# A two-layer language-model tower: experts dispatched for three and a half sequences in two groups, each with a DRAM region per expert

### What is the reference?

```python
x_norm = _layernorm(x, ln_g, ln_b)
xf = x_norm.reshape(B * S, D)                  # 4 * 512 tokens, D = 128
probs = jax.nn.softmax(xf @ gate_w, axis=-1)   # E = 8 experts
dispatch_w, expert_idx = jax.lax.top_k(probs, TOP_K)   # TOP_K = 2
combine = jnp.sum(jax.nn.one_hot(expert_idx, E) * dispatch_w[..., None], axis=1)
out = jnp.zeros_like(xf)
for e in range(E):
    h = jax.nn.gelu(xf @ w1[e] + b1[e], approximate=False)    # 128 -> 512
    y = h @ w2[e] + b2[e]                                     # 512 -> 128
    out = out + combine[:, e:e + 1] * y
return x + out.reshape(B, S, D)

# and around it
h = tok(x)
h = h + attn0(_layernorm(h))     # qkv_w, then ln_g, ln_b and out_w inside
h = h + ffn0(_layernorm(h))
h = h + attn1(_layernorm(h))
h = h + ffn1(_layernorm(h))      # the experts above
```

### What was edited?

Sequences 0 to 2 become one dispatched group, and the first half of sequence 3 (256 tokens) a second one; the dense experts take the other 256 tokens. The first group has 31 tiles of 128 rows and the second 11, where three groups of 15 stood. Each expert has a region of its own in a group's DRAM buffer, large enough for all the group's tokens, so a row's place depends on its rank within the expert alone, and each sequence scatters as soon as it is routed. A section Z, once per group, works out how many tiles each expert has, and for every tile its expert and the address of its first row; SyncE loads each tile from the address in a register. The dense experts' weights come in a ring of three buffers, and SyncE too follows an ORDER of its own. In ORDER all K turns now stand behind the second attention of all sequences.

Norms are folded: the first attention's input is centred through its weight (mean matrix times weight), the division by the deviation follows on the product, and TensorE makes the transposed embeddings by a matmul. Likewise the norm inside the first attention goes through `wo0` and its bias. Smaller norms merge into the following sum.

```diff
-SPARSE = B - 1
-TILES = (2 * S - E) // P + E
+HALF = T // 2
+LEAD = 3
+CHUNKS = (LEAD * T, (B - LEAD - 1) * T + HALF)
+CAP = tuple(n * P for n in CHUNKS)
+NT = tuple((2 * n * P - E) // P + E for n in CHUNKS)
+BATCHES = [(g, j, min(T, NT[g] - j)) for g in range(2) for j in range(0, NT[g], T)]
+OF_TILE = [(g, j) for g in range(2) for j in range(NT[g])]
+PART = (T, T, T, HALF)
+OWN = 20
+WAYS = 3
...
-    xs, ys = ([nc.dram_tensor(name + str(b), (TILES * P, D), F32, kind="Internal").ap() for b in range(SPARSE)]
-              for name in ("dealt", "experts_out"))
+    xs = [nc.dram_tensor("dealt%d" % g, (E * CAP[g], D), F32, kind="Internal").ap() for g in range(2)]
+    ys = [nc.dram_tensor("experts_out%d" % g, (NT[g] * P, D), F32, kind="Internal").ap() for g in range(2)]
...
+            def section_X(q, ph):
+                g, j, m = BATCHES[q]
+                for b in range(LEAD * g, LAST[g] + 1):
+                    sp.wait_ge(s_deal[b], 16 * 2 * PART[b])
+                wait(sp, "Z.dve.oi", g)
...
+                for t in range(j, j + m):
+                    at = sp.value_load(off[g][0:1, t:t + 1], min_val=0, max_val=E * CAP[g] - P)
+                    sp.dma_start(tiles(g, t, 1)[:, 0, :], xs[g][bass.ds(at, P), :]).then_inc(s_xg[q], 16)
+
+            def section_L(n, ph):
+                g, j = OF_TILE[n]
+                wait(sp, "Z.dve.ei", g)
+                e = sp.value_load(eid[g][0:1, j:j + 1], min_val=0, max_val=E - 1)
+                wait(sp, "K.pe.up", n - WAYS)
+                sp.dma_start(w1s[n % WAYS][:], a["ew1"].rearrange("p e f -> p (e f)")[:, bass.ds(e * FF, FF)])\
+                  .then_inc(s_w1s[n % WAYS], 16)
+                wait(sp, "K.pe2.down", n - WAYS)
+                sp.dma_start(w2s[n % WAYS][:], a["ew2"].rearrange("p e f -> p (e f)")[:, bass.ds(e * FF, FF)])\
+                  .then_inc(s_w2s[n % WAYS], 16)
+
+            def section_W(q, ph):
+                g, j, m = BATCHES[q]
+                wait(sp, "K.dve2.y", NT[0] * g + j + m - 1)
+                sp.dma_start(ys[g][j * P:(j + m) * P].rearrange("(j p) d -> p j d", p=P), tiles(g, j, m))\
+                  .then_inc(s_ys[g], 16)
+
+            def section_V(e, ph):
+                wait(sp, "H.pe.w2", B - 1)
+                wait(sp, "J.pe.up1", e - WAYS)
+                wait(sp, "J.pe2.down", e - WAYS)
+                for k, src in enumerate((a["ew1"], a["ew2"])):
+                    sp.dma_start(jw[e % WAYS][:, k, :], src[:, e, :]).then_inc(s_jw[e % WAYS], 16)
...
             def section_Y(b, ph):
                 if ph == 0:
-                    pool.wait_ge(s_ys[b], 16)
+                    g = b // LEAD
+                    wait(pool, "Z.dve.pi", g)
+                    pool.wait_ge(s_ys[g], 16 * sum(x[0] == g for x in BATCHES))
+                    wait(pool, "C.pe.kv", B - 1)
                     wait(pool, "Y.dve.b3", b - 1)
...
+            pe.matmul(bank[5][:, 0:3 * D], mean[:], wqkv0[:], start=True, stop=True).then_inc(s_fold, 1)
...
+                    pe.matmul(p3[:], wtok1[:], eT1[i][:], start=True, stop=False)
+                    wait(pe, "T.act.eT2", b)
+                    did(pe.matmul(p3[:], wtok2[:], eT2[i][:], start=False, stop=True), "T.pe.xT", b)
...
-                    normalise("E", b, res, mv_e, rstd_e, res)
-                    wait(dve, "E.dve.x3", b)
-                    did(dve.tensor_tensor(res[:], res[:], lnw[:, 0, :].unsqueeze(1).to_broadcast([P, T, D]), ALU.mult),
-                        "E.dve.g", b)
-                    wait(dve, "E.dve.g", b)
+                    wait(dve, "E.pool.rstd", b)
                     wait(dve, "D.pool.hb", b)
-                    did(dve.tensor_tensor(hb, hb, res[:], ALU.add), "E.dve.h", b)
+                    for t in range(T):
+                        wait(dve, "E.dve.g%d" % t, b)
+                        ht_ = h[:, b * T + t, :]
+                        did(dve.scalar_tensor_tensor(ht_, res[:, t, :], rstd_e[:, t:t + 1], ht_, ALU.mult, ALU.add),
+                            "E.dve.h%d" % t, b)
...
 ORDER, TensorE, around the end of the second attention (after)
+        "G14.5 Q0.0 G14.4 G13.8 G15.4 K0.1 G14.8 K1.1 G15.8 Q1.0 Q2.0 Q3.0 K0.3 K2.1 K1.3 I2.11 I3.3 K3.1 K2.3 "
+        "I3.5 K3.3 K4.1 J0.0 Q4.0 R3.1 I3.9 K4.3 K5.1 K6.1 J1.0 K5.3 K7.1 I3.11 K6.3 K7.3 K8.1 Q5.0 Q6.0 Q7.0 "
...
+        "K38.3 K39.1 K40.1 K39.3 K41.1 J5.0 K40.3 J6.0 K41.3 J5.2 J7.0 J6.2 J7.2"),
```

More of the change, by code:

```diff
@@ L27 @@
 LN_MERGE = 0.03
-SPARSE = B - 1
-TILES = (2 * S - E) // P + E
+HALF = T // 2
[6 more added lines that the diff above has]
+PART = (T, T, T, HALF)
+LAST = (LEAD - 1, B - 1)
+OWN = 20
+WAYS = 3
 LN_INV_MAX = 18.420680743952367
 STEPS = {
[L38 to L42, removed]
+    "T.dve": ["prod", "sum", "bias", "max", "sub", "den", "rden", "alpha", "scaled"],
+    "T.act": ["exp", "eT1", "eT2", "xT", "h"],
+    "T.pe": ["tr1", "tr2", "xT", "h"],
+    "A.dve": ["st%d" % t for t in range(T)] + ["mv%d" % t for t in range(T)] + ["eps"] + ["qkv%d" % t for t in range(T)],
     "A.pool": ["rstd", "hb"],
-    "A.pe": ["tr"] + ["qkv%d" % t for t in range(T)],
-    "A.act": ["xT"],
+    "A.pe": ["qkv%d" % t for t in range(T)],
     "B.act": ["sq", "ln", "rn", "qn", "tq", "uu", "lnu", "kabs", "qt", "tanh", "sin", "cos"],
@@ L53 @@
     "O.act": ["oT"],
-    "O.dve": ["st%d" % t for t in range(T)] + ["mv%d" % t for t in range(T)] + ["eps"] + ["x%d" % t for t in range(T)] + ["h"],
+    "O.dve": ["st%d" % t for t in range(T)] + ["mv%d" % t for t in range(T)] + ["eps"] + ["h%d" % t for t in range(T)],
     "O.pool": ["rstd"],
@@ L66 @@
     "E.dve": ["res"] + ["st%d" % t for t in range(T)] + ["mv%d" % t for t in range(T)] + ["eps"]
-    + ["x%d" % t for t in range(T)] + ["g", "h"],
+    + ["g%d" % t for t in range(T)] + ["h%d" % t for t in range(T)],
     "E.pool": ["rstd"],
@@ L93 @@
     "G.dve2": ["h"],
-    "I.dve": ["st%d" % t for t in range(T)] + ["mv%d" % t for t in range(T)] + ["ve", "vv"] + ["x%d" % t for t in range(T)]
-    + ["y%d" % t for t in range(T)] + ["h", "max", "sub", "den", "rden", "p"] + ["top%d" % t for t in range(T)]
+    "I.dve": ["st%d" % t for t in range(T)] + ["mv%d" % t for t in range(T)] + ["ve", "vv"] + ["y%d" % t for t in range(T)]
+    + ["s1", "s2"] + ["x%d" % t for t in range(T)] + ["max", "sub", "den", "rden", "p"] + ["top%d" % t for t in range(T)]
     + ["at%d" % t for t in range(T)] + ["is0", "is1", "c0", "c1", "c"],
@@ L100 @@
     "I.dve2": ["h"],
-    "R.dve": ["m"] + ["c%d" % t for t in range(T)] + ["gt", "nt", "in", "ex", "pb", "pos", "pk", "pr", "pi",
-                                                       "ej", "er", "em", "ei", "w"],
+    "R.dve": ["m", "w"] + ["c%d" % t for t in range(T)] + ["rk", "at", "pk", "pr", "pi"],
+    "Z.dve": ["gt", "nt", "in", "ej", "er", "em", "ei", "en", "eb", "ed", "eo", "el", "oi", "ex", "pos", "pk", "pr", "pi"],
     "R.pe": ["cnt"],
@@ L259, in lm_tower @@
         ss = [take([P, PAIRS, P]) for i in range(2)]
-        xg = take([P, TILES, D])
+        xg0 = take([P, OWN, D])
         hid = [take([P, S]) for i in range(2)]
-        rt = few("rt", [P, 8, T, E])
+        rt = few("rt", [P, 6, T, E])
         cmb = [few("cmb%d" % i, [P, T, E]) for i in range(B)]
-        posi = [few("posi%d" % i, [P, 2, T], I32) for i in range(2)]
-        eid = [few("eid%d" % i, [P, TILES], I32) for i in range(2)]
-        wts = [few("wts%d" % i, [P, T, 2]) for i in range(2)]
-        posf = few("posf", [P, 2, T])
-        before = few("before", [P, T + 1, E])
+        posi = [few("posi%d" % i, [P, 2, CHUNKS[i]], I32) for i in range(2)]
+        goal = [few("goal%d" % i, [P, 2, T], I32) for i in range(B)]
+        spot = few("spot", [P, T, E])
+        spots = few("spots", [P, 2, T, E])
+        spotf = few("spotf", [P, 2, T])
+        off = [few("off%d" % i, [P, NT[i]], I32) for i in range(2)]
+        eid = [few("eid%d" % i, [P, NT[i]], I32) for i in range(2)]
+        wts = [few("wts%d" % i, [P, n, 2]) for i, n in enumerate((LEAD * T, (B - LEAD) * T))]
+        isx = few("isx", [P, 2, LEAD * T, E])
+        rm = few("rm", [P, T, E])
+        ranks = few("ranks", [P, LEAD * T, E])
+        pos = few("pos", [P, LEAD * T, E])
+        pk = few("pk", [P, 2, LEAD * T, E])
+        posf = few("posf", [P, 2, LEAD * T])
+        before = few("before", [P, LEAD * T + 1, E])
+        over = few("over", [P, E, LEAD * T])
         ntile = few("ntile", [P, 3, E])
-        first = few("first", [P, T, E])
-        ej = few("ej", [P, TILES, E])
-        ejr = few("ejr", [P, 2, TILES])
+        ej = few("ej", [P, NT[0], E])
+        ejr = few("ejr", [P, 5, NT[0]])
+        ejn = few("ejn", [P, NT[0], E])
         w1s = [sb("w1s%d" % i, [P, FF]) for i in range(3)]
         w2s = [sb("w2s%d" % i, [P, FF]) for i in range(3)]
-        yg = sb("yg", [P, 2, T, D])
         la = sb("la", [P, PAIRS, S])
@@ L315, in lm_tower @@
         xb, res = xn_d, xn_d
-        xn_i = [sb("xn_i%d" % i, [P, T, D]) for i in range(2)]
```

(221 more changed lines are left out.)

307 lines of the change are left out of this document (134 added, 173 removed), and 95 rows, old and new, of tables (GROUPS, ORDER).

### What did one profiled run look like?

How to read it: one execution, slowest core, us unless ns; L and a number is a source line. 1 busy time by engine, 2 the same in 40 slices (tenths; PEclk the granted TensorE clock), 3 DMA queues, 4 the chain that set the end, 5 groups by cost and what they waited for, 6 DMA issues and landing times.

```text
span 469.9 us, 9043 instructions
## 1 busy us (share of the span) xinstructions
PE 414.3 (88%) x3033; PEld 322.7 (69%) x3033; DVE 288.5 (61%) x907; ACT 239.1 (51%) x474; POOL 128.3 (27%) x129
## 2 busy tenths in 40 slices
PE   2435659886999999999999999999999899999996
PEld 1433548555457864689998658898768797987866
DVE  1368897888999969954667683815894144031204
ACT  1113746481677344535586735256793547544151
POOL 6760311352040211540200772111260510000060
PEclk9997596999999999999999999999999999999999
DMA  5993000000000000172453389426343945340311
GB/s 153 366 370 160 2 0 1 1 2 0 2 0 1 1 2 0 35 225 67 136 187 97 113 249 414 136 62 207 104 132 93 285 132 160 107 120 22 85 46 45
DMA packets 34149, 50.78 MB, mean 108 GB/s; under 512 B 4649, under 2 KB 19760, under 8 KB 33464
## 3 DMA queue, kind: packets, MB, share of 16 engines
q1 hardware_dynamic: 31512, 41.02, 27.1%
q0 software_dynamic: 2304, 4.99, 3.6%
q10 hardware_dynamic: 288, 4.19, 2.2%
HBM read 41.68 MB, written 8.52 MB: 107 GB/s over the span
## 4 chain that ended last, share of the span: by engine, by line
PE 60%; DVE 16%; issue 7%; DMA 6%; ACT 5%; POOL 5%; SPq 0%; DVEq 0%; ACTq 0%; POOLq 0%
PE bank L839 8%; PE bank L832 7%; PE bank L999 7%; PE bank L991 6%; PE bank L877 3%; POOL yg L681 3%; PE bank L871 2%; PE bank L890 2%; PE bank L862 2%; PE bank L906 2%; DVE lb L1463 2%; PE bank L929 2%; PE bank L914 2%; PE bank L922 2%; DMA yg<-experts_out,arena 2%
## 5 line engine op out<-in xcount | busy, mean ns | idle before, releaser
L1202 ACT ACTIVATE arena<-bank,arena 128x128 f32<-128x128 f32 x180 | 51.1, 370 | 43.0 <-PE bank L991 42.5
L991 PE MATMUL bank<-arena,w1s 128*128 128x128 f32 x360 | 47.7, 277 | 1.6 <-DMA w1s<-in_ew 1.6
L999 PE MATMUL bank<-w2s,arena 128*128 128x128 f32 x360 | 47.2, 277 | 0.6 <-DVE h L1489 0.6
L999 PEld LDWEIGHTS bank<-w2s,arena 128*128 128x128 f32 x360 | 43.7, 192 | 4.9 <-issue 3.7
L991 PEld LDWEIGHTS bank<-arena,w1s 128*128 128x128 f32 x360 | 43.6, 192 | 3.0 <-issue 2.8
L681 POOL DMA_INDIRECT yg<-experts_out,arena x24 | 23.0, 958 | 79.9 <-DMA experts_out<-arena 73.4
L670 POOL DMA_INDIRECT dealt<-xn_i,arena x24 | 27.8, 1159 | 30.6 <-DVE arena L1603 16.5
L1617 DVE COPY arena<-bank 128x128 f32<-128x128 f32 x45 | 12.3, 287 | 37.0 <-PE bank L999 37.0
L1014 ACT ACT_TABLE_LOAD x24 | 30.8, 1283 | 1.2 <-PEq L1711 0.8
L877 PE MATMUL bank<-xT_f,wq 128*128 128x512 f32 x64 | 28.7, 597 | 0.6 <-DVE lb L1470 0.6
L832 PE MATMUL bank<-xT_i,big 128*128 128x512 f32 x64 | 28.7, 594 | 0.0
(11 more groups left out here) (240 smaller groups left out, 952.6 us busy)
## 6 DMA issues: line engine op xcount, KB each, us to landing
w1s<-in_ew SPq DMA_DIRECT2D x45, 256.0 KB, 3.3
w2s<-in_ew SPq DMA_DIRECT2D x45, 256.0 KB, 3.2
big<-in_tv SPq DMA_DIRECT2D x2, 2048.0 KB
big<-in_ew ACTq DMA_DIRECT2D x2, 2048.0 KB, 15.1
dealt<-lb SPq DMA_DIRECT2D x3, 960.0 KB, 8.9
arena<-dealt SPq DMA_DIRECT2D x3, 960.0 KB, 5.8
experts_out<-arena SPq DMA_DIRECT2D x3, 960.0 KB, 5.2
wq<-in_wq SPq DMA_DIRECT2D x1, 1024.0 KB, 18.2
```

The lines of the kernel that those rows point to most:

```text
L991: last = pe.matmul(p[:, c * P:(c + 1) * P], w1s[n % 3][:, c * P:(c + 1) * P], xg[:, j, :], start=True, stop=True)
L999: last = pe.matmul(p[:, 0:D], hid[n % 2][:, c * P:(c + 1) * P], w2s[n % 3][:, c * D:(c + 1) * D], start=(c == 0), stop=(c == FC - 1))
L1202: last = act.activation(hid[n % 2][:, c * P:(c + 1) * P], of("K.up", n)[:, c * P:(c + 1) * P], ACT.Gelu, bias=eb1[:].rearrange("p e c -> p ...
```

### How long did it take before?

| what | before |
|---|---|
| time, median of 3 | 474.24 us (470.18 to 474.31) |
| the profiled execution: its own time / span in the trace | 471.65 us / 469.9 us |
| TensorE busy | 414.3 us, 88% of the span |
| VectorE busy | 288.5 us, 61% |
| ScalarE busy | 239.1 us, 51% |
| GpSimd busy | 128.3 us, 27% |
| DMA | 50.78 MB, mean 108 GB/s |

### What was expected?

TensorE was taken to bound the kernel from the eleventh slice to the next to last. 35.6 + 6 - 5 - 8 - 3 - 6 = about 20 us net, about 25 with VectorE work gone: 448 us from 474, range 430 to 465.

### Faster or slower?

Slower: a run takes 0.94% more time than it did.

The changed kernel took 476.71 us (median; 474.43 to 479.64), the kernel before 471.92 us in the same sessions: a ratio of 1.0094, 95% interval 1.0067 to 1.0122. It is slower by just under 1%. The profiled execution of after took 479.4 us, with a span of 477.4 us in the trace; it is one of the slower ones.

A forecast was written before the change was run, and what follows sets the result against it.

The forecast's parts named there:

- 3 us of stalls in the one stretch of tiles: Dispatched tiles in one stretch, each with 512 KB of weights, about 240 GB/s and more: 3 us of stalls given back.
- the strongest way to the other side: Tiles run at the pace of weight loads and issues: 3 us each instead of 2.1, 38 us back, about 480; slower 0.08.
- the middle case: Whole kernel: time within 1% of the kernel before, chance 0.05.
- 35.6 us of TensorE work to be removed: Dense experts and dispatched tiles: 29.3 and 6.3 us of TensorE work taken away, all on the path.
- The dense half: Dense experts of the last sequence, 256 tokens instead of 512: half of 58.6 us goes, 29.3 us.
- 6.3 us: Dispatched tiles: 42 instead of 45 at 2.1 us each remove this much TensorE work.
- The 6 us that the forecast did have for the end: Kernel end: the second group's store, gathers and sum partly stand alone, 6 us given back.
- 6 - 5 = 1: Early slices: folded norms bring 6 us back; added transposed embedding matmuls, against the transposes they replace, cost 5 us.
- the filling lost beside the attention: All 42 tiles come after every sequence's attention and no longer fill gaps beside it: 8 us given back.
- The 5 us more: VectorE: small copies and half the output sums gone raise the net gain from about 20 to about 25 us.

### Why was the prediction wrong?

The forecast was 448 us, range 430 to 465, from 474; measured were 476.7 us against 471.9 us before.

The main cause is that the 42 dispatched tiles now run in one stretch with little other TensorE work beside them but the halved dense experts, and there they run at the pace at which SyncE's queue brings their weights. With the weight reloads taken away, and nothing else, the kernel took 451.9 us instead of 476.7, 24.8 us less. In its trace the tiles end 25.5 us sooner, TensorE's idle time in their stretch falls from 26.9 to 11.1 us, and the tiles' own matmuls take 6.7 us less, at a mean granted clock of 0.96 instead of 0.93.

Point by point:

- The estimate of 3 us of stalls in the one stretch of tiles is the step that failed. It compared the bytes that the tiles need, about 240 GB/s and more, with the best slice of the trace, 414 GB/s, and saw room. TensorE waited 18.3 us for weights there. The bytes did not set the pace: with up to four tiles' rows in one load from a fixed place, the same bytes went through 16.4 us sooner, at 222 instead of 203 GB/s. What limits is the in-order queue that issues the loads, and the loop of three buffers. In the trace of the changed kernel a tile's two weight loads take 1.59 us of that queue and its row load, by an address in a register, 1.10 us: 113 us of the 155 us in which the tiles' loads are issued, before any wait. With the rows in one load the kernel took 461.6 us; with a fourth weight buffer 468.5 us; with half the bytes in each weight load, which also made each issue longer, 472.9 us. Each takes back a part; how they add up was not run. Before, the same three buffers and the same queue cost TensorE 1.6 us of waiting in all; there attention and dense matmuls stood between the tiles.
- The forecast had named this as the strongest way to the other side: 3 us a tile, about 480 us, in a case to which it gave 0.08. (Its own 38 us, added to 448, would make 486.) The trace shows (149.0 - 31.3)/42 = 2.8 us a tile, with the dense experts taken off, and the kernel took 476.7 us: slower by just under 1%, so in the middle case, to which the forecast gave 0.05.
- Of the 35.6 us of TensorE work to be removed 24.2 came: 153.5 us in the experts' groups became 129.3. The dense half went as forecast (58.6 to 31.3 us). The dispatched tiles did not shrink by 6.3 us but grew by 3.1, from 2.11 to 2.33 us a tile, with the clock at half in five places behind waits; without reloading a tile took 91.3/42 = 2.17 us. The 2.33 us are those of one execution: in the one profiled with two gather buffers, with equal waits for weights, a tile took 2.25 us.
- A second term was missing: the gathers and sums of the first group, 16 us a sequence in a single buffer, 47 us for three. They start only when that group's last results are stored, and their output stores stand in SyncE's queue before the last dense weights. With a second buffer alone the kernel took 470.4 us, and on top of no reloading 446.6 instead of 451.9 us: 5 to 6 us either way. The 6 us that the forecast did have for the end, the second group's store, gathers and sum, held roughly: 8.5 us pass after TensorE's last matmul, where 3.9 did before.
- The early part gained more than forecast. The second attention's first product of queries and keys starts at 137.9 instead of 147.3 us, before either kernel has run an expert tile: 8 to 10 us by this and the matmuls around it, where 6 - 5 = 1 had been forecast. Which of the folded norms, or of the turns moved in ORDER, brought it was not run.
- For the filling lost beside the attention 8 us had been forecast; TensorE's idle time between 111 and 312.6 us rose from 4.9 to 10.3 us. The 5 us more that the forecast took for work gone from VectorE had no row behind it.

With the weight reloads and the single gather buffer taken away, the kernel took 446.6 us: these two are 30.1 us together. That this is close to the forecast of 448 us is in part luck: that kernel leaves out the loading which the forecast had counted in, and the early part had gained some 8 us more than forecast.

### What carries over to other kernels?

In this kernel, work that streams its operands was better left among work that doesn't. Before such work is gathered into one stretch, its pace is to be priced by the queue that issues its loads (time for each issue with its register reads, times the number of issues, plus the wait, issue and landing of the buffer loop), not only by bytes against the best rate seen. A grouping that turns one large load into many register-addressed ones pays for each in the same queue, here 0.49 us of kernel time for each issue on average. Look also at what stands behind a waiting store in an in-order queue. And gaps cost twice where the clock falls behind them.

### What did the runs show of the hardware that was not expected?

Halving a weight load from 256 KB on 128 partitions to 128 KB on 64 shortened its landing only from 3.4 to 2.8 us, and made its issue longer: the median issue held SyncE's queue for 0.47 us (first matrix) and 0.54 us (second) instead of 0.34. A load from an address in a register held the queue for 1.10 us, of which the issue itself is 0.34 us and the register read 0.27 us. A batch of eight gathers had landed 2.4 to 2.5 us after the start of its last one where the expert weights were not reloaded, and 2.5 to 4.9 us after it in the changed kernel. The mean granted clock was 0.93 in a stretch in which TensorE was busy 82% of the time: full for most of it, and near half in five places, each behind a wait of 1.8 to 3.4 us. It was 1.00 in the same stretch of the kernel before, at 98% busy; the tiles' matmuls took 2.33 us a tile in the one and 2.11 us in the other.
